# Turning the unrolled loop over images into a loop with a register counter, with another order of stages

### What is the reference?

```python
def _L0_cond_ref(x, h_lang, Wd, bd, Wu, bu, Wdd, bdd, Wdu, bdu):
    dWd = ((h_lang @ Wdd.T + bdd) * DELTA_SCALE).reshape(B, BN, D)
    dWu = ((h_lang @ Wdu.T + bdu) * DELTA_SCALE).reshape(B, D, BN)
    down = jax.nn.relu(jnp.einsum('bld,bnd->bln', x, Wd + dWd) + bd)
    return x + jnp.einsum('bln,bdn->bld', down, Wu + dWu) + bu
...
def _attention(x, W_q, W_k, W_v, W_o):
    q, k, v = split(x @ W_q.T), split(x @ W_k.T), split(x @ W_v.T)
    attn = softmax(scale * einsum('bnqd,bnkd->bnqk', q, k))
    return merge(einsum('bnqk,bnkd->bnqd', attn, v)) @ W_o.T

x = x + a_alpha * _attention(_ada_rmsnorm(x, t, attn_gamma_w, attn_beta_w), W_q, W_k, W_v, W_o)
return x + f_alpha * _swiglu(_ada_rmsnorm(x, t, ffn_gamma_w, ffn_beta_w), gate_w, hidden_w, out_w, out_b)
```

### Which lines change?

The loop over images becomes a loop of the engine itself: the body of the first three images (two on SyncE) stands once in the program, the image number is in a register, and slices and waited values that depend on it are computed from that register. The last image stays written out. `FIRST_SOME`, `IN_ATT` and `MID` get other contents.

```diff
-            return conds[:, kind, 2 * b + c:2 * b + c + 1]
+            return conds[:, kind, bass.ds(2 * b + c, 1)]
...
-        FIRST_SOME = (1, 2, 1, 2, 2)
+        FIRST_SOME = (2, 2, 1, 1, 1)
...
-        IN_ATT = {4: ['moved', 'xT'], 5: ['xcopy'], 7: ['xsplit'], 9: ['down', 'relu'], 11: ['up'], 12: ['resid'], 13: ['squares'], 15: ['sum', 'rroot'], 17: ['rows'], 18: ['scale', 'affine'], 19: ['split'], 23: ['qk0', 'qksplit0'], 25: ['qk1'], 29: ['qksplit1']}
+        IN_ATT = {4: ["moved", "xT"], 5: ["xcopy"], 6: ["xsplit"], 8: ["down"], 9: ["relu"], 11: ["up"], 12: ["resid"],
+                  13: ["squares"], 15: ["sum"], 16: ["rroot"], 17: ["rows"], 18: ["scale", "affine"], 19: ["split"],
+                  21: ["qk0"], 22: ["qksplit0"], 23: ["qk1"], 25: ["qksplit1"]}
...
-        MID = ['uturn3', 'bank_left', 'unorm3', 'va0', 'outp0', 'va1', 'va2', 'va3', 'vcopy0', 'vcopy1', 'outp1', 'xtwo', 'back_sum', 'before0', 'before1', 'back_rows', 'before2', 'back_low', 'before3', 'gate0', 'before4', 'hid0']
+        MID = ["bank_left", "uturn3", "outp0", "unorm3", "va0", "va1", "va2", "va3", "outp1", "vcopy0", "vcopy1", "xtwo", "before0",
+               "back_sum", "before1", "back_rows", "before2", "back_low", "gate0", "before3", "hid0", "before4"]
...
-                for b in range(B - 2):
+                with sp.Fori(0, B - 2) as b:
                     body(b, True, True)
...
-                for b in range(B - 1):
+                with pe.Fori(0, B - 1) as b:
                     body(b, True)
                 body(B - 1, False)
```

More of the change, by code:

```diff
@@ L343, in load_x @@
                 def load_x(f):
-                    sp.dma_start(xnat[:], x[f:f + 1].rearrange("b (t p) d -> p (b t) d", p=P)).then_inc(x_loaded, 16)
+                    sp.dma_start(xnat[:], x[bass.ds(f, 1)].rearrange("b (t p) d -> p (b t) d", p=P)).then_inc(x_loaded, 16)
                 def load_dw(f, m, loaded):
                     for e in range(2):
-                        src = dw_scr[m, 2 * f + e:2 * f + e + 1].rearrange("o c r n -> r (o c) n")
+                        src = dw_scr[m, bass.ds(2 * f + e, 1)].rearrange("o c r n -> r (o c) n")
                         dst = dwl[e:P:2, m * D:(m + 1) * D].rearrange("p (c n) -> p c n", c=2)
@@ L411, in body @@
                     sp.sem_inc(passed_s, 1)
-                    sp.dma_start(out[b:b + 1].rearrange("b (t p) d -> p (b t) d", p=P), onat[:]).then_inc(out_stored, 16)
+                    sp.dma_start(out[bass.ds(b, 1)].rearrange("b (t p) d -> p (b t) d", p=P), onat[:]).then_inc(out_stored, 16)
                     sp.wait_ge(out_stored, 16 * b + 16)
@@ L838, in s_hid @@
                         for c in range(DC):
-                            nc.scalar.activation(xb[:, c, :], xb[:, c, :], ACT.Identity, bias=aob[:, b:b + 1, c]).then_inc(bias_added, 1)
+                            nc.scalar.activation(xb[:, c, :], xb[:, c, :], ACT.Identity, bias=aob[:, bass.ds(b, 1), c]).then_inc(bias_added, 1)
                 def s_xcopy(f, first):
@@ L908, in _ @@
                 first_front(front)
-                for b in range(B - 1):
+                with sc.Fori(0, B - 1) as b:
                     body(b, True)
@@ L1089, in s_back_rows @@
                     for c in range(DC):
-                        nc.vector.scalar_tensor_tensor(yn[:, c, :], xb[:, c, :], gamma38[:, 2 * b + c:2 * b + c + 1], ps[:, 7, :],
+                        nc.vector.scalar_tensor_tensor(yn[:, c, :], xb[:, c, :], gamma38[:, bass.ds(2 * b + c, 1)], ps[:, 7, :],
                                                        ALU.mult, ALU.mult).then_inc(yn_scaled, 1)
@@ L1161, in _ @@
                 first_front(front)
-                for b in range(B - 1):
+                with dve.Fori(0, B - 1) as b:
                     body(b, True)
@@ L1252, in _ @@
                 first_front(front)
-                for b in range(B - 1):
+                with pool.Fori(0, B - 1) as b:
                     body(b, True)
```

### What did one profiled run look like?

The page is one execution under the profiler, slowest core; times in us unless marked ns, Lnnn a source line. Parts: engine busy times, 40 slices in busy tenths (PEclk is TensorE's granted clock), DMA queues, the critical chain, the costliest instruction groups (busy, mean ns, idle before and its releaser), DMA issues.

```text
span 589.4 us, 6810 instructions
## 1 busy us (share of the span) xinstructions
PE 514.1 (87%) x2535; PEld 283.3 (48%) x2535; DVE 360.7 (61%) x632; ACT 246.3 (42%) x438; POOL 122.5 (21%) x112
## 2 busy tenths in 40 slices
PE   6899566589999789989997999899879998986896
PEld 4666355312324557743245677333356762213784
DVE  2455544685777477778675777785766777713322
ACT  2446534212675231256751312667513117672311
POOL 0311552320231012232400122324001220000131
PEclk9999868755999969999999799999987999999899
DMA  9998615930013840010139400100591001000001
GB/s 295 366 405 293 199 59 168 237 79 1 1 55 109 216 106 1 0 37 2 54 115 236 79 1 2 36 2 1 163 236 31 1 2 36 2 0 1 1 1 36
DMA packets 43456, 53.95 MB, mean 92 GB/s; under 512 B 5856, under 2 KB 40416, under 8 KB 41504
## 3 DMA queue, kind: packets, MB, share of 16 engines
q1 hardware_dynamic: 42768, 52.61, 30.0%
q0 software_dynamic: 576, 0.79, 0.5%
q10 hardware_dynamic: 80, 0.13, 0.1%
HBM read 37.62 MB, written 15.73 MB: 91 GB/s over the span
## 4 chain that ended last, share of the span: by engine, by line
PE 71%; DVE 12%; DMA 5%; ACT 5%; issue 3%; SPq 1%; POOL 1%; POOLq 0%; DVEq 0%; ACTq 0%
PE ps L670 11%; PE ps L720 11%; PE ps L643 10%; DVE negmax L1033 7%; PE ps L660 6%; PE ps L725 5%; PE ps L498 5%; PE ps L702 4%; ACT probs L825 4%; PE ps L610 3%; PE ps L509 3%; DMA dd_in<-in_L_cond_Wdd 2%; PE ps L706 2%; PE ps L624 2%; DMA kst<-qk_scr 1%
## 5 line engine op out<-in xcount | busy, mean ns | idle before, releaser
L1033 DVE TENSOR_REDUCE negmax<-ps 128x1 f32<-128x512 f32 x256 | 163.6, 683 | 60.0 <-PE ps L643 57.6
L825 ACT ACTIVATE probs<-ps 128x512 f32<-128x512 f32 x256 | 137.1, 600 | 97.0 <-PE ps L660 96.3
L643 PE MATMUL ps<-kst,qst 96*128 96x512 bf16 x256 | 102.3, 432 | 26.6 <-DVE negmax L1033 16.5
L660 PE MATMUL ps<-qst,kst 98*128 98x512 bf16 x256 | 89.2, 394 | 5.0 <-ACT probs L825 4.9
L670 PE MATMUL ps<-probs,vaug 128*32 128x512 f32 x512 | 69.9, 619 | 6.0 <-ACT probs L825 3.8
L1238 POOL TENSOR_TENSOR acts<-act,acts 128x512 fp32r<-128x512 f32 x32 | 41.1, 1284 | 133.9 <-DVE acts L1112 133.9
L831 ACT ACTIVATE sg<-ps 128x512 f32<-128x512 f32 x32 | 19.1, 597 | 117.5 <-PE ps L725 117.5
L643 PEld LDWEIGHTS ps<-kst,qst 96*128 96x128 bf16 x256 | 22.9, 102 | 85.4 <-DVE negmax L1033 62.9
L660 PEld LDWEIGHTS ps<-qst,kst 98*128 98x128 bf16 x256 | 22.2, 100 | 78.2 <-ACT probs L825 63.2
L720 PE MATMUL ps<-ys,gw 128*128 128x512 f32 x128 | 42.7, 459 | 1.7 <-ACT ys L817 1.7
L1110 DVE TENSOR_TENSOR act<-ps,sg 128x512 f32<-128x512 f32 x32 | 22.1, 692 | 34.0 <-PE ps L725 34.0
(11 more groups left out here) (150 smaller groups left out, 647.9 us busy)
## 6 DMA issues: line engine op xcount, KB each, us to landing
dd_in<-in_L_cond_Wdu SPq DMA_DIRECT2D x8, 1024.0 KB, 8.2
dd_in<-in_L_cond_Wdd SPq DMA_DIRECT2D x7, 1024.0 KB, 7.4
qst<-qk_scr SPq DMA_DIRECT2D x8, 768.0 KB, 6.1
kst<-qk_scr SPq DMA_DIRECT2D x8, 768.0 KB, 8.9
qk_scr<-qs SPq DMA_DIRECT2D x8, 384.0 KB, 5.6
qk_scr<-ks SPq DMA_DIRECT2D x8, 384.0 KB, 6.1
xnat<-in_x SPq DMA_DIRECT2D x4, 512.0 KB, 7.1
qk_scr<-qs SPq DMA_DIRECT2D x8, 256.0 KB, 5.8
```

Source lines behind the costliest of these rows:

```text
L643: pe.matmul(ps[:, bank, :], qst[0:KMAX, h, t * P:(t + 1) * P], kst[0:KMAX, h, :], start=True, stop=True).then_inc(max_ready, 1)
L660: pe.matmul(ps[:, 4 + t % 3, :], kst[0:KALL, 4 * g + j, kt * P:(kt + 1) * P], qst[0:KALL, 4 * g + j, :], start=True, stop=True).then_inc(s ...
L825: nc.scalar.activation(probs[:, s % NPR, j, :], ps[:, 4 + t % 3, :], ACT.Exp, scale=SCALE).then_inc(exp_done, 1)
L1033: nc.vector.tensor_reduce(negmax[:, h, t:t + 1], ps[:, bank, :], AX_X, ALU.max, negate=True).then_inc(max_read, 1)
```

### How long did it take before?

| | |
|---|---|
| median of 3 runs | 593.78 us |
| profiled execution | 591.58 us, span 589.4 us, granted TensorE clock 0.918 |
| TensorE matmul busy | 514.1 us (87%) |
| VectorE busy | 360.7 us (61%) |
| ScalarE busy | 246.3 us (42%) |
| GpSimd busy | 122.5 us (21%) |
| chain that ended last | TensorE 71%, VectorE 12%, DMA 5%, ScalarE 5%, issue 3% |

### What was expected?

TensorE was taken to set the pace, with GpSimd and SyncE costs mostly hidden. From 593.8 us, 6 for jumps, 12 for register work and 0 for the orders gave 611.8, so 612 us, between 598 and 636 in 8 of 10 cases.

### Did it help?

The kernel now needs 0.7% more time.

Over six runs each the median of the kernel after is 597.88 us and that of the kernel before 594.42 us; the ratio is 1.007 with a 95% interval of 1.0049 to 1.0093. By this ratio the kernel after is 4.2 us slower (the two medians are 3.5 us apart), far less than the 18 us forecast. The profiled execution of the kernel after is a long one, 603.03 us, where its six timed runs lie between 596.43 and 598.88 us, and that of the kernel before is the shortest of its six. So the two spans (601.2 and 589.4 us) must not be subtracted; stretches that start at the same piece of work can be. Of their difference 5.5 us lie ahead of the first image's attention, which begins at 144.2 us before and at 149.7 us after.

A forecast was written before the change was run, and what follows sets the result against it.

The forecast's parts named there:

- TensorE sets the pace, and what costs it time is paid nearly in full: Second image's stretches: TensorE busy 52.90 of 58.00 us (feed-forward) and 54.26 of 59.00 us (attention), so its delays count nearly fully.
- A jump costs 3 us, 6 us for two: At the loop's end: each engine jumps back twice, taken as 3 us per jump for instruction fetching, 6 us together.
- Register work adds 0.05 us to each of 80 handoffs, 12 us: Waits in the loop: comparing with register values adds 0.05 us to each of 80 handoffs per image, 12 us over three.
- The orders sum to zero: New stage orders: about 1 us per image returned by earlier score blocks, 1 us lost by closer adapter, query and key stages.
- Two score blocks in front of the square sums return 1 us per image: Two score blocks fill the 2.4 us in which VectorE and ScalarE make the squares, returning about 1 us per image.
- The other side: Register work and jump hidden, earlier score blocks and stacks return 1 to 2 us per image: 590 us; faster chance 0.09.

### Why was the prediction wrong, and what the time is made of?

The forecast was 612 us, 598 to 636, slower with a chance of 0.85. Measured was 597.88 us, slower by a ratio of 1.007. The side was right and the reason mostly not: the steps that were given a price cost next to nothing, and the step that was set to zero holds the main cause.

**The main cause.** The new order places two stages of the next image's front part so that TensorE comes to them before their operands exist. An image's attention part, from ScalarE's residual copy to the fourth transposition of head outputs, grows from 49.29 to 51.40 us in the second image. The first stage is the inverse root of the first normalisation (`rroot`): moved from half step 15 to 16 of the list `IN_ATT` (a half step is two of the attention's score products, and the list names the one behind which a stage is put), it stands behind VectorE's transposition of head outputs, and TensorE's row products, which come next, wait 1.44 us for it. The second is the first query product (`qk0`), moved from half step 23 to 21, ahead of GpSimd's low parts of the normalised rows. With the new lists and no loop the attention part took 51.28 us, with the loop and the old lists 49.41 us.

With only the root moved in the kernel before, the attention part took 50.76 us; with only the query and key stages moved, 50.70 us. With only the root put back in the kernel after it still took 51.27 us, and with both put back 49.86 us, and the device time was 1.0008 of before (0.9976 to 1.0041). The two don't add up (1.47 and 1.41 us alone, 1.54 together, from 51.40 to 49.86), since both make TensorE wait for one and the same chain on VectorE and GpSimd. Neither placement moves that chain: in the kernel after the low parts end 32.8 us into the image, with the root put back too, and in the kernel before 32.3 us, with the root moved too. A TensorE that was held at the row products comes to the query product later by as much and no longer waits there. The remaining 0.57 us of the 2.11 goes with what was left in. Of these, 0.12 us are what the loop alone shows; the rest is there already at the square sums of the first normalisation, which end 23.40 us into the image with the new lists alone and 22.95 us before. Ahead of them in this part only the adapter stages were moved, one half step earlier; no run moved them by themselves.

**TensorE sets the pace, and what costs it time is paid nearly in full.** Right for the attention part, only in part right for the sum. Three attention parts grew by 6.36 us, the images in the loop by 5.2 us in the profiles, and the device time by 4.2 us in the ratio. Moving the root alone lengthened the second image's attention part by 1.47 us and shortened the feed-forward part behind it from 66.82 to 65.49 us, at a granted clock of 0.95 instead of 0.92. So a shift of work also changed how long the engine ran at 1.2 GHz, the lower of its two levels; what decides that, no run shows.

**A jump costs 3 us, 6 us for two.** Wrong: the price was taken from the landing time of the smallest transfer, as if an engine waited for its instructions at the jump. The score product after the jump starts 0.22 us after the maxima product before it, exactly as in the kernel without a jump, and VectorE's maxima go on at the same pace. TensorE's two taken branches are 0.24 and 0.21 us long in the trace, and are carried out while matmuls queued before them run; those of VectorE are 0.06 to 0.07 us. Nor was there much to wait for. In the kernel after, the queue that brings instructions in blocks of 16 KB fetched one at 245 us and the next at 505 us, and both jumps of TensorE, at about 267 and 385 us, lie between; the smaller instruction queue fetched one block of 8 KB there, at 268 us. The written-out kernel fetched 9 and 5 blocks in as long a stretch. The Trainium skill, page "Runtime: NRT & Kernel Launch", section "Instruction fetch mechanics", says that a taken branch to a target outside the loaded pages stalls the engine until the page is fetched. No stall of TensorE or VectorE is seen here. (SyncE, whose loop covers two images, jumps once and not twice, which changes nothing in the sum.)

**Register work adds 0.05 us to each of 80 handoffs, 12 us.** Wrong, and it is the overlap that was missed, not the amount of work. With the loop alone, TensorE carries out 15.0 us of register operations, 0.03 us each, and 14.7 us of them lie beneath matmuls that are running. The attention parts grew by 0.20, 0.12 and 0.17 us, 0.5 us in all, and a handoff from VectorE to TensorE is still 0.05 us. The feed-forward part, compared at an equal granted clock, grew too: from 66.18 to 66.55 us in the third image with the old lists, from 65.32 to 65.93 us in the third and from 65.51 to 65.79 us in the second with the new ones (the last with the root put back). An estimate from these differences, 0.1 to 0.2 us and 0.3 to 0.6 us per image, is 1.2 to 2.4 us for the three images. Part of it is the clock and not the loop's own work: with the loop and the old lists the half clock reaches into the third image's square sums, which take 2.37 us instead of 1.95.

**The orders sum to zero.** Wrong, and this was the step that mattered. The forecast set 1 us per image lost, for stages that come closer together, against 1 us returned. With the new lists and no loop the second image's attention part lost 2.0 us, and nothing is seen to come back in the feed-forward part at an equal granted clock (65.51 us, against 65.49 with the old lists and the root moved). It was set by feel: the half steps weren't laid beside the times in the trace. The trace of before had them: the root's mean at 285.42 us, the transposition at 286.90 us, the row products at 287.21 us. One half step later the root stands behind that transposition, which waits for TensorE, and 1.0 us of GpSimd comes after it.

**Two score blocks in front of the square sums return 1 us per image.** Not seen. From the fourth transposition of heads to the second normalisation the second image took 12.84 us before and 13.04 us after, though TensorE's wait ahead of the square sums fell from 1.93 to 1.61 us. The feed-forward part as a whole took 66.82 us in both, at the same granted clock of 0.92.

**The other side.** The case for faster (590 us: register work done beside matmuls, the jump hidden) was right that both are hidden, and wrong about the orders. It described the loop better than the sum did.

What stays open is the loop's own cost in device time. With the loop alone the kernel took 1.0053 of before (1.0015 to 1.0091), 0.9 to 5.4 us. With the loop, the new middle order, the earlier adapter stages and the two stages put back it took 1.0008 (0.9976 to 1.0041), at most 2.4 us. The profile of the loop alone has TensorE at half clock already on the second image's square sums (3.57 us instead of 1.95); whether the loop brings this about, or the runs' starts did, wasn't tried. The estimate of 1.2 to 2.4 us from the stretches lies within both intervals.

### What carries over to other kernels?

Where engines walk a common list of stages in order, put a stage on an engine only where its operands exist by then in the trace. Lay each moved stage beside the end of its producer, and look at what the producer's own engine has in front of it: a 0.12 us operation behind a transposition that waits held TensorE for 1.44 us. If putting one placement back returns nothing, look for a second one that waits for the same chain before calling the first harmless. And don't price a loop's jumps and register waits by latencies of other things; look in the trace for the branch, the register operations and the fetches themselves, see whether they lie beneath queued work, and measure the loop alone.

### What did the runs show of the hardware?

- Two taken jumps on each computing engine and about 1,100 more instructions, nearly all of them register operations, in a 600 us kernel left no gap at the jump and 0.12 to 0.20 us per attention part. A taken branch took 0.21 to 0.24 us on TensorE and 0.06 to 0.07 us on VectorE, a register operation 0.03 and 0.04 us.
- A loop body of some 117 us, with about 1,000 matmuls and weight loads of TensorE, ran its second and third round with next to no fetching of instructions: no 16 KB block between 245 and 505 us, and one of 8 KB.
- VectorE kept its order strictly. It idled 1.64 us before the transposition with the inputs of its next operation ready. The Trainium skill, page "TensorE: Matmul & The Clock Gate", section "Architectural detail: the array is 16× 32×32, not 1× 128×128", calls the queues of ScalarE and VectorE strict first in, first out; the trace agrees for VectorE.
- TensorE's clock is a source of scatter as large as the effect. The second image's feed-forward part took 65.49, 66.82 and 68.66 us at granted clocks of 0.95, 0.92 and 0.90 with as many matmuls (the kernel before with the root moved, as it was, and with the loop alone). In one session 30 of 31 runs of the kernel before lay between 589.55 and 596.64 us and one took 599.61 us, so differences under some 3 us are better read from stretches of the trace than from device time.
- The profile's chain that ended last puts idle time under "issue" where it finds no releaser: in the kernel after, 29.18 us of GpSimd's wait for VectorE stood there, which the view of the waits names. With the same lists and no loop, so with waits for constants, it had none of these pieces.
